# Sparse attention: GpSimd's splits and sums moved to VectorE, TensorE's side work spread over the groups of a batch

**Trace summary.** The page is one execution under the profiler, slowest core; times in us unless marked ns, Lnnn a source line. Parts: engine busy times, 40 slices in busy tenths (PEclk is TensorE's granted clock), DMA queues, the critical chain, the costliest instruction groups (busy, mean ns, idle before and its releaser), DMA issues. The chain is left out here.

```text
span 2951.1 us, 61282 instructions
## 1 busy us (share of the span) xinstructions
PE 2392.8 (81%) x22176; PEld 1355.7 (46%) x22176; DVE 2423.5 (82%) x5252; ACT 2162.5 (73%) x2732; POOL 747.7 (25%) x1754
## 2 busy tenths in 40 slices
PE   5777776989999678888887888888878888876997
PEld 2232322344444335555555555555555555543775
DVE  5878886866666599999999999999999999957334
ACT  5777774113333379999999999999999999955332
POOL 0212121012222233333333333333332333200000
PEclk9999998799999789989989999999999999977999
DMA  6000000114444589999999999999999999970001
GB/s 190 2 3 3 3 3 2 50 58 117 111 107 119 109 139 177 175 180 174 169 170 187 175 178 167 178 174 170 169 185 177 172 176 182 187 179 31 1 0 50
DMA packets 1114606, 354.19 MB, mean 120 GB/s; under 512 B 1074906, under 2 KB 1088970, under 8 KB 1114340
## 3 DMA queue, kind: packets, MB, share of 16 engines
q1 hardware_dynamic: 1114340, 350.69, 62.6%
HBM read 75.03 MB, written 39.90 MB: 39 GB/s over the span
## 5 line engine op out<-in xcount | busy, mean ns | idle before, releaser
L1285 DVE TENSOR_SCALAR_CACHE_REDUCE p_sc<-p_ps_s 128x1000 f32<-128x1000 f32 x1344 | 1516.0, 1195 | 52.6 <-PE p_ps_s L1187 45.9
L1262 ACT ACTIVATE p_e<-p_sc,p_bias,q_scales 128x3072 uint16<-128x3072 f32 x448 | 1290.9, 2882 | 83.4 <-POOL p_bias L1139 78.8
L1187 PE MATMUL p_ps_s<-p_kT,p_qs 96*128 96x500 bf16 x2688 | 858.9, 403 | 303.3 <-DVE p_sc L1285 284.0
L1215 PEld LDWEIGHTS p_ps_o<-p_vh,p_et 128*128 128x128 f16 (+1 forms) x10528 | 473.4, 98 | 350.1 <-issue 63.6
L1215 PE MATMUL p_ps_o<-p_vh,p_et 128*128 128x32 f16 (+1 forms) x10528 | 477.0, 178 | 9.6 <-ACT p_et L1246 5.1
L1187 PEld LDWEIGHTS p_ps_s<-p_kT,p_qs 96*128 96x128 bf16 x2688 | 164.2, 100 | 432.1 <-DVE p_sc L1285 380.6
L1198 PE MATMUL p_ps_t<-identb,p_e 128*128 128x128 bf16 x3360 | 285.1, 232 | 4.4 <-ACT p_et L1246 4.4
L544 PE MATMUL p_ps_u<-p_pair,p_w 128*64 128x448 f32 x896 | 218.8, 578 | 62.7 <-DVE p_pair L375 43.3
L375 DVE TENSOR_SCALAR p_pair<-p_hn,p_hb 128x112 f32<-128x112 f32 x1120 | 258.4, 302 | 0.0
L888 ACT ACTIVATE p_part<-p_kd 125x512 bf16<-125x512 f32 x48 | 30.2, 630 | 255.3 <-DVE p_kd L949 255.3
L448 ACT ACTIVATE p_u<-p_ps_u,p_b 128x448 f32<-128x448 f32 x224 | 140.8, 629 | 101.0 <-PE p_ps_u L544 100.9
(11 more groups left out here) (185 smaller groups left out, 2856.1 us busy)
## 6 DMA issues: line engine op xcount, KB each, us to landing
k_parts_T<-p_kTs SPq DMA_DIRECT2D x96, 187.5 KB, 5.7
p_kT<-k_parts_T SPq DMA_DIRECT2D x96, 187.5 KB, 3.2
p_ctxT<-in_ctxT SPq DMA_DIRECT2D x24, 500.0 KB, 4.0
v_rows<-p_vf SPq DMA_DIRECT2D x48, 250.0 KB
p_vf<-v_rows SPq DMA_DIRECT2D x48, 192.0 KB, 3.3
p_et<-p_e SPq DMA_TRANSPOSE x448, 5.3
p_qs<-q_ints_T SPq DMA_DIRECT2D x48, 112.0 KB, 2.6
p_xa<-in_x SPq DMA_DIRECT2D x4, 896.0 KB, 10.4
```

The costliest lines, as they stand in the source:

```text
L1187: ins = pe.matmul(ps_s[:, g % 2, b, 0:MW], qs[:, h % 2, t * P:(t + 1) * P], kT[:, h % 2, g * GW + b * MW:g * GW + (b + 1) * MW], start=Tru ...
L1215: ins = pe.matmul(ps_o[:, h % 2, t * HD:(t + 1) * HD], et[0:rows, par, j, :].bitcast(FP16), vh[0:rows, h % 2, j * HD:(j + 1) * HD], start= ...
L1262: act.activation(e[:, par, lo:hi], sc[:, par, lo:hi], ACT.Exp, bias=bias[:, par:par + 1], scale=sq[:].rearrange("p h t -> p (h t)")[:, ds( ...
L1285: dve.tensor_scalar(sc[:, par, g * GW:(g + 1) * GW].rearrange("p (b n) -> p b n", b=GB), ps_s[:, g % 2, :, 0:MW], 1.0, None, ALU.mult, ALU ...
```

**Old kernel.**

- median of 3 runs: 2957.61 us (2954.0 to 2957.75)
- profiled execution: 2952.92 us, its span 2951.1 us
- VectorE busy: 2423.5 us (82%)
- TensorE matmul busy: 2392.8 us (81%)
- ScalarE busy: 2162.5 us (73%)
- GpSimd busy: 747.7 us (25%)
- first and last top-k of the sparse attention: start at 66.1 and 495.1 us

**Computes.**

```python
def _L0_attn_ref(x, gamma, beta, W1, b1, W2, b2, W3, b3, Wqkv, bqkv, Wout, bout):
    # D = 512, K = 64, NUM_HEADS = 32, HEAD_DIM = 2, SPARSITY = 0.1; B, S, d = x.shape
    xn = (x - mu) * jax.lax.rsqrt(var + LN_EPS) * gamma + beta
    h = jnp.einsum('bsd,fd->bsf', xn, W1)
    pair = jax.nn.relu(h[:, :, None, :] - h[:, None, :, :] + b1)
    pair = jax.nn.relu(jnp.einsum('bijf,gf->bijg', pair, W2) + b2)
    sim = jnp.einsum('bijg,og->bijo', pair, W3)[..., 0] + b3[0]
    sim = sim.at[:, diag, diag].set(0.0)
    _, top_idx = jax.lax.top_k(sim, max(1, int(S * SPARSITY)))   # 11 of 112
    mask = mask.at[bidx, iidx, top_idx].set(0.0)                 # -inf elsewhere
    q, k, v = heads of xn @ Wqkv.T + bqkv
    attn = jax.nn.softmax(q k^T / sqrt(HEAD_DIM) + mask, axis=-1)
    out = jnp.einsum('bsk,dk->bsd', attn v, Wout) + bout
    return x + out
```

**Change tried.** GpSimd's program is gone. Its split of k and v (five dependent operations on 112x128) follows the eviction of q, k, v on VectorE, and its two trees of additions become one `tensor_reduce` each on VectorE, over 112x352 and 112x704 elements. On TensorE the projection of h gets a semaphore of its own and stands apart from that of q, k, v, which is cut into two halves; the 33 matmuls of the gather are cut into four parts behind groups 8 to 11. ScalarE's eviction of the transposed x is cut into two halves. Several steps get other group numbers.

```diff
@@ -119,7 +119,6 @@
         rankT = sb("rankT", [S, S], BF16)
         onehot = sb("onehot", [S, TOP, S], BF16)
         prodk, prodv = sb("prodk", [S, TOP, SK]), sb("prodv", [S, TOP, SK])
-        five, two, one, odd = (sb(n, [S, k, SK]) for n, k in (("five", 5), ("two", 2), ("one", 1), ("odd", 1)))
         aos = sb("aos", [S, SK])
         sc, ex = sb("sc", [S, TOP, SH]), sb("ex", [S, TOP, SH])
         mx, den, rden = sb("mx", [S, SH]), sb("den", [S, SH]), sb("rden", [S, SH])
@@ -140,18 +139,19 @@
         s_in, s_x = sem("s_in"), [sem(f"s_x{q}") for q in range(XQ)]
...
 
         AHEAD = 2
 
 
-        TOPK, MASKT, HOTS, SCORE, MIX, SCALE, NORM, HN, PROJ = 4, 5, 7, 10, 1, 3, 0, 9, 12
-        T_MASK, T_COUNT, T_GATHER, T_AO, T_X, T_HQ = 4, 6, 8, 9, 0, 2
-        A_EX, A_AO, A_X, A_H = 12, 11, 1, 5
+        TOPK, MASKT, HOTS, SCORE, MIX, SCALE, NORM, HN, PROJ = 4, 6, 7, 12, 1, 2, 0, 5, 13
+        T_X, T_H, T_QKV, T_MASK, T_COUNT, T_AO = 0, 3, (6, 7), 5, 6, 9
+        T_GATHER = ((8, 0, 2), (9, 2, 5), (10, 5, 8), (11, 8, TOP))
+        A_EX, A_AO, A_X, A_H = 13, 11, (1, 2), 4
         DV = 5
         loads = [
             (w1[:], a["W1T"].rearrange("(c p) f -> p c f", p=P)),
@@ -211,46 +211,6 @@
                     sp.dma_start(simr[BASE[q]:BASE[q] + 4 * n, :],
                                  sims[q * QUAD:q * QUAD + n, :].rearrange("m (r j) -> m r j", j=S)).then_inc(s_sim, 16)
             sp.wait_ge(s_sim, 64 * B)
-
-        @block.gpsimd
-        def _(pool):
-            soft = Chain(pool, s_soft)
-
-            def fold(rows, width, out, signal):
-
-                soft.link(pool.tensor_tensor(five[:, :, 0:width], rows[:, 0:5, :], rows[:, 5:10, :], ALU.add))
-                pool.tensor_tensor(odd[:, 0, 0:width], five[:, 4, 0:width], rows[:, 10, :], ALU.add)
-                soft.link(pool.tensor_tensor(two[:, :, 0:width], five[:, 0:2, 0:width], five[:, 2:4, 0:width], ALU.add))
-                soft.link(pool.tensor_tensor(one[:, 0, 0:width], two[:, 0, 0:width], two[:, 1, 0:width], ALU.add))
-                pool.tensor_tensor(out, one[:, 0, 0:width], odd[:, 0, 0:width], ALU.add).then_inc(signal, 1)
-
-            def split(b, par):
-
-                pool.wait_ge(s_qkv, b + 1)
-                later(pool, s_g, b - 1)
-                kv = qkv[:, par, SK:3 * SK]
-                soft.link(pool.tensor_copy(kvp[:, par, 0, :], kv))
-                soft.link(pool.tensor_tensor(kvr[:, 0, :], kv, kvp[:, par, 0, :], ALU.subtract))
-                soft.link(pool.tensor_copy(kvp[:, par, 1, :], kvr[:, 0, :]))
-                soft.link(pool.tensor_tensor(kvr[:, 1, :], kvr[:, 0, :], kvp[:, par, 1, :], ALU.subtract))
-                pool.tensor_copy(kvp[:, par, 2, :], kvr[:, 1, :]).then_inc(s_kvp, 1)
-
-            def weigh(b):
-
-                pool.wait_ge(s_ex, b + 1)
-                later(pool, s_ao, b)
-                fold(ex, SH, den[:], s_den)
-                pool.wait_ge(s_den, b + 1)
-                pool.wait_ge(s_pv, b + 1)
-                fold(prodv, SK, aos[:], s_aos)
-                pool.wait_ge(s_aos, b + 1)
-
-            split(0, 0)
-            for b in range(B + 1):
-                if b < B - 1:
-                    split(b + 1, (b + 1) % 2)
-                if b >= 1:
-                    weigh(b - 1)
 
         @block.vector
         def _(dve):
@@ -293,8 +253,15 @@
 
             def project(b, par):
 
-                later(dve, s_kvp, b - 1)
+                dve.wait_ge(s_hq, b + 1)
                 dve.tensor_tensor(qkv[:, par, :], ps_hq[0:S, 256:256 + 3 * SK], bqkv[:], ALU.add).then_inc(s_qkv, 1)
+                dve.wait_ge(s_qkv, b + 1)
+                kv = qkv[:, par, SK:3 * SK]
+                post.link(dve.tensor_copy(kvp[:, par, 0, :], kv))
+                post.link(dve.tensor_tensor(kvr[:, 0, :], kv, kvp[:, par, 0, :], ALU.subtract))
+                post.link(dve.tensor_copy(kvp[:, par, 1, :], kvr[:, 0, :]))
+                post.link(dve.tensor_tensor(kvr[:, 1, :], kvr[:, 0, :], kvp[:, par, 1, :], ALU.subtract))
+                dve.tensor_copy(kvp[:, par, 2, :], kvr[:, 1, :]).then_inc(s_kvp, 1)
 
             def topk(b):
 
@@ -335,7 +302,7 @@
             def mix(b):
 
                 dve.wait_ge(s_ex, b + 1)
-                later(dve, s_aos, b)
+                dve.tensor_reduce(den[:], ex[:].rearrange("s t h -> s h t"), X, ALU.add).then_inc(s_den, 1)
                 for e in range(SD):
                     o = prodv[:].rearrange("s t (h e) -> s t h e", e=SD)
                     g = got_v.rearrange("s t (h e) -> s t h e", e=SD)
@@ -343,6 +310,9 @@
                 ins.then_inc(s_pv, 1)
 
             def scale(b):
+
+                dve.wait_ge(s_pv, b + 1)
+                dve.tensor_reduce(aos[:], prodv[:].rearrange("s t k -> s k t"), X, ALU.add).then_inc(s_aos, 1)
 
                 dve.wait_ge(s_den, b + 1)
                 post.link(dve.reciprocal(rden[:], den[:]))
@@ -389,14 +359,14 @@
             act.activation(tmp[:], var[:], ACT.Sqrt).then_inc(s_sqrt, 1)
             act.preload_act_table(ACT.Exp)
 
-            def evac_x(b):
+            def evac_x(b, half):
                 act.wait_ge(s_xT, b + 1)
-                for c in range(DC):
+                for c in range(half * DC // 2, (half + 1) * DC // 2):
                     act.activation(xnT[:, c, :], ps_xT[:, c, 0:S], ACT.Identity, bias=beta[:, c:c + 1],
                                    scale=gamma[:, c:c + 1]).then_inc(s_xnT, 1)
 
             def evac_h(b, par):
-                act.wait_ge(s_hq, b + 1)
+                act.wait_ge(s_h, b + 1)
                 act.activation(hb[:, par, :], ps_hq[:, 0:S], ACT.Identity, bias=b1[:, 0:1]).then_inc(s_hb, 1)
 
             def evac_sim(b):
@@ -421,7 +391,8 @@
                 if b >= 2:
                     steps += [(A_AO, lambda: evac_ao(b - 2))]
                 if b < B - 1:
-                    steps += [(A_X, lambda: evac_x(b + 1)), (A_H, lambda: evac_h(b + 1, 1 - par))]
+                    steps += [(at, lambda half=half: evac_x(b + 1, half)) for half, at in enumerate(A_X)]
+                    steps += [(A_H, lambda: evac_h(b + 1, 1 - par))]
                 if b >= B:
                     for _, step in steps:
                         step()
@@ -450,7 +421,8 @@
                 schedule(steps, relus)
 
             act.wait_ge(s_in, LOADED)
-            evac_x(0)
+            evac_x(0, 0)
+            evac_x(0, 1)
             evac_h(0, 0)
             for b in range(B + 2):
                 run(b, b % 2)
@@ -468,17 +440,22 @@
                     ins = pe.transpose(ps_xT[:, c, 0:S], xn[:, c * P:(c + 1) * P], ident[0:S, 0:S])
                 ins.then_inc(s_xT, 1)
 
-            def hqkv(b):
+            def project_h(b):
                 pe.wait_ge(s_xnT, DC * (b + 1))
-                if not isinstance(b, int) or b > 0:
-                    pe.wait_ge(s_qkv, b)
-                    pe.wait_ge(s_hn, b)
+                later(pe, s_qkv, b)
+                later(pe, s_hn, b)
                 for c in range(DC):
-                    pe.matmul(ps_hq[:, 0:S], w1[:, c, :], xnT[:, c, :], start=(c == 0), stop=(c == DC - 1))
-                for c in range(DC):
+                    ins = pe.matmul(ps_hq[:, 0:S], w1[:, c, :], xnT[:, c, :], start=(c == 0), stop=(c == DC - 1))
+                ins.then_inc(s_h, 1)
+
+            def project_qkv(b, half):
+                pe.wait_ge(s_hb, b + 1)
+                pe.wait_ge(s_hn, b + 1)
+                for c in range(half * DC // 2, (half + 1) * DC // 2):
                     ins = pe.matmul(ps_hq[0:S, 256:256 + 3 * SK], xnT[:, c, :], wqkv[:, c, :],
                                     start=(c == 0), stop=(c == DC - 1))
-                ins.then_inc(s_hq, 1)
+                if half == 1:
+                    ins.then_inc(s_hq, 1)
 
             def layer3(b, g):
                 at = g % 4 * QUAD
@@ -504,16 +481,18 @@
                 pe.wait_ge(s_mTs, b + 1)
                 pe.matmul(ps_cum, tri[:], maskT[:], start=True, stop=True).then_inc(s_cum, 1)
 
-            def gather(b, par):
-                pe.wait_ge(s_oh, b + 1)
-                pe.wait_ge(s_kvp, b + 1)
-                later(pe, s_pk, b)
-                later(pe, s_pv, b)
-                for t in range(TOP):
+            def gather(b, par, lo, hi):
+                if lo == 0:
+                    pe.wait_ge(s_oh, b + 1)
+                    pe.wait_ge(s_kvp, b + 1)
+                    later(pe, s_pk, b)
+                    later(pe, s_pv, b)
+                for t in range(lo, hi):
                     for part in range(3):
                         ins = pe.matmul(gathered[:, t, :], onehot[:, t, :], kvp[:, par, part, :],
                                         start=(part == 0), stop=(part == 2))
-                ins.then_inc(s_g, 1)
+                if hi == TOP:
+                    ins.then_inc(s_g, 1)
 
             def ao_back(b):
                 pe.wait_ge(s_ao, b + 1)
@@ -523,12 +502,13 @@
             def run(b, par):
```

(22 more changed lines are left out.)

**Effect.** Change in run time: +0.34%.

The change made the kernel a little slower: 2969.77 us, median of 12 runs (2960.24 to 2978.75), against 2957.68 us for 12 runs of the kernel before beside them. The recorded ratio is 1.0034, with a 95% interval of 1.0022 to 1.0046 (the quotient of the two medians is 1.0041).

The account below looks back on a forecast made before the run. No engine is full in the sparse attention; VectorE is busiest and the waits decide. Per batch 1.1 - 1.7 - 1.0 - 0.5 = -2.1 us at best, two thirds taken: 1.4 us in 15 batches, 21 us, so 2937 us, 2910 to 2960.

Parts of the forecast that it names:

- I expect a wait of about 1 us to stay, 1.0 us gained: VectorE's wait for the gather before the scores: from 2.0 us a batch to about 1 us.
- the strongest way to the other side: TensorE reaches group 11 late, gather wait 4 us, top-k's wait only filled: about +1.4 us a batch, 2979 us.
- 0.17 for slower: Whole kernel: chance 0.17 that the change makes it slower, against 0.70 for faster and 0.13 for no change.
- 3.5 us added, 1.1 net: VectorE, per batch: reductions and split operations add 3.5 us, faster pairs give back about 2.4, leaving 1.1.
- should almost vanish: 1.7 us gained: VectorE's wait for the similarities before the top-k: about 2 us more work there fills it, gaining 1.7 us a batch.
- Smoother feeding of TensorE behind the top-k, half a microsecond less: Behind the top-k in the sparse attention: TensorE is fed more smoothly, 0.5 us a batch less.
- a gain of the size forecast: Sparse attention: 1.4 us a batch less over 15 batches, 21 us.

Follow-up runs that it names:

- the move alone: Kernel before with only splits and sums moved from GpSimd to VectorE, group numbers and TensorE's program as before: 2974.72 us, ratio 1.0047.
- the spread alone: Kernel before with new group numbers (scaling stays at 3), four-part gather and cut projections, splits and sums kept on GpSimd: 2972.66 us, ratio 1.0047.

**Why the prediction was wrong.**

The main cause of the loss is the place of the gather. Its last part stands behind group 11 in TensorE's program, while VectorE asks for it after group 12. Counted from the one-hot matrices, which the gather needs, VectorE asks after 4.7 us and TensorE ends the last part after 8.3. VectorE waited 3.7 us a batch there. With the gather in one piece behind group 8, and nothing else altered, that wait was 0.4 us, the sparse attention took 409.0 instead of 447.7 us from the first to the last top-k (429.0 before the change), and the kernel 2925.6 us, 1.0% faster than before, where the change had made it 0.34% slower.

The place is the larger part and the cutting the smaller. In one piece behind group 11 the gather still made VectorE wait 3.2 us a batch; the sparse attention took 435.1 us and the kernel 2954.1 us, the same as before the change (ratio 0.9987, 0.9970 to 1.0004). So the late place alone used up what the rest of the change gains, and the cutting into four parts, 12.6 us more in the sparse attention, turned that into a loss.

- **The step that failed: "I expect a wait of about 1 us to stay, 1.0 us gained" before the scores.** The wait went from 2.0 to 3.7 us, 1.7 lost. The mistake was to count in groups, as if group 11 ended on TensorE before, or at most 1 us after, group 12 on VectorE. VectorE runs ahead: its five groups of pairs took 4.78 us. TensorE was busy without a gap in that time, and still had ahead of it half a projection, groups 8 to 11, the multiplications by W3 and the gather's own 2.7 us. The case named as the strongest way to the other side, TensorE so late that the wait grows to 4 us, and 2979 us, is the one that happened at the gather: 3.7 us, and the kernel took 2969.8 us. It was held unlikely (0.17 for slower) without the rows of TensorE around the gather being laid beside those of VectorE.
- **The price of the move, "3.5 us added, 1.1 net", was right.** Measured were 3.4 us added and 2.5 us given back by the pairs, 0.9 net, and VectorE's busy time in a batch rose from 23.15 to 23.88 us. The Trainium skill's page "SBUF — State Buffer", in "Who interferes with whom", says that VectorE and GpSimd share a pair of ports, held by one instruction at a time. This trace agrees as far as it goes: with GpSimd empty a pair costs 0.198 us instead of 0.234. With the move alone it cost the same 0.198 us, and in the new order with the work left on GpSimd 0.230.
- **The wait for the similarities "should almost vanish: 1.7 us gained".** It fell by 0.9 us, to 0.8. With the move alone, under the old group numbers, it fell by 0.4 us only, the wait for the transposed mask grew from 0.7 to 1.6 us, and the kernel took 0.47% longer than before. Added work fills a wait only if what is waited for does not get later with it. In the old order the splits stand after group 12 and ahead of the pairs of group 13, which the similarities need; that this is why the wait stayed was not tried by itself.
- **"Smoother feeding of TensorE behind the top-k, half a microsecond less", came out about right**, if it is read as VectorE's waits for the mask and the counts there: they fell from 1.0 to 0.2 us a batch, and a new wait of 0.3 us for h stands against that. The terms as measured are then 0.9 for the move, 1.7 more at the gather, 0.9 less at the similarities, 0.8 less here and 0.3 more for h: 1.2 us a batch longer, near the 1.25 us by which it grew.
- **The parts don't add up.** The move alone and the spread alone each lost about 0.47%, both together 0.34%, and both with the gather whole behind group 8 gained 1.0%. With that gather the batch at full clock takes 26.7 us with the work on either engine. It needs the late scores too: with the same gather and the scores back after group 10 VectorE waited 2.3 us a batch, and the kernel took 2966.9 us. So a gain of the size forecast was there in the other parts of the change, and the gather's late end and its cutting took more than all of it.
- **Not named: the clock.** The mean granted TensorE clock of the steady part fell from 0.97 to 0.91. It is a smaller share: batches at 0.99 or 1.00 took 29.07 us after the change and 28.04 before, 1.0 of the 1.25 us by which the mean batch grew. Why it fell lower was not tried.

**What to carry to other kernels.**

When engines work through the same groups in program order, a hand-over is early or late by the time each engine needs to reach it, not by its group number: lay the two engines' timelines side by side from the last common event (here the one-hot matrices) and add up the times on both sides. Spreading a block of work over later groups delays its end, and it pays only if its reader asks later still; put the block where its end meets the reader. A change that moves several hand-overs is to be judged with one of them put back at a time, since parts that lose alone can gain together.

**What the runs showed of the hardware.**

TensorE's granted clock fell after its own waits. Stretches of 2 us of the kernel after (from and to, us; length; busy us and instructions of TensorE's matmuls, its weight loads, VectorE, ScalarE and GpSimd; granted TensorE clock; DMA share, GB/s):

```profile
116.00:118.00 2.00, 2.00 (x19) 0.56 (x16) 1.54 (x3) 1.17 (x3) 0.00 (x0) 1.00 0.00 0
118.00:120.00 2.00, 0.14 (x4) 0.00 (x0) 1.97 (x7) 0.00 (x0) 0.00 (x0) 1.00 0.00 0
120.00:122.00 2.00, 1.20 (x4) 0.20 (x4) 1.83 (x9) 0.59 (x2) 0.00 (x0) 0.70 0.00 0
122.00:124.00 2.00, 1.90 (x6) 0.45 (x8) 2.00 (x11) 2.00 (x9) 0.00 (x0) 0.50 0.00 0
```

And of the kernel before:

```profile
108.00:110.00 2.00, 0.22 (x4) 0.14 (x4) 1.97 (x9) 1.80 (x6) 0.00 (x0) 1.00 0.00 0
110.00:112.00 2.00, 2.00 (x12) 0.41 (x14) 2.00 (x9) 0.96 (x3) 0.79 (x2) 1.00 0.02 4
...
136.00:138.00 2.00, 0.22 (x4) 0.04 (x2) 1.97 (x8) 1.91 (x6) 0.00 (x0) 1.00 0.00 0
138.00:140.00 2.00, 2.00 (x8) 0.35 (x8) 2.00 (x10) 0.78 (x2) 0.69 (x2) 0.77 0.00 0
```

A clock of 0.50 is 1.2 GHz, the lower of its two levels; the four matmuls of a group then take 1.76 us (at 123.73 us) instead of 0.97. After the change TensorE had waited 2.03 us for the pairs of group 13 before the clock fell; before it, 1.78 us, and there the same gap was followed by a fall in one batch and not in another. The Trainium skill's page "TensorE: Matmul & The Clock Gate", in "HAM oscillation — how this bites in real kernels", describes a clock that falls again and again when bursts of matmuls are separated by waits. These traces agree that the falls follow the waits, here of 2.03 and 1.78 us, and show that not every wait is followed by one.
